# The high and low W1 parts of a tile's expert fetched by DMA into a ring of four, in place of two VectorE copies

### Which function is being tuned?

```python
# layer 1: x + relu(softmax(leaky(left[:, None] + right[None, :]), where adj) @ layernorm(x))
# layer 2, on xt = layernorm(x), N = 4096 tokens, D = 128, E = 8, H = 512
probs = jax.nn.softmax(xt @ Wr + br, axis=-1)
top_p, top_idx = jax.lax.top_k(probs, 2)
weights = top_p / top_p.sum(axis=-1, keepdims=True)
xn = (xt - mu) * jax.lax.rsqrt(var + LN_EPS)
xe = xn[None, :, :] * ln_g[:, None, :] + ln_b[:, None, :]
h = jax.nn.gelu(jnp.einsum('end,edh->enh', xe, W1) + b1[:, None, :], approximate=False)
y = jnp.einsum('enh,ehd->end', h, W2) + b2[:, None, :]
out = (weights[:, :, None] * sel).sum(axis=1)      # sel: y of the two chosen experts
return x + out
```

### What was edited?

SyncE, after it has issued the rows of a tile, reads the tile's expert from the table and issues two DMAs from SBUF to SBUF, 128 partitions x 2 KB each (256 KB each, 512 KB a tile), into `w1e`, now a ring of four tiles outside the space that it shared with the adjacency ring. A slot is reused once `up` of four tiles earlier is done. VectorE's `fetch_w1` and `first_w1` are gone. SyncE's first rows now also wait until GpSimd has made the last low part of W1 (`w1_split`); before, VectorE waited for that.

```diff
@@ -65,6 +65,7 @@
 UNROLL = 8
 LAST = (NT - 1) // UNROLL
 XS = 4
+WS = 4
 PADS = E * REGION
 SPARE = NT - 2 * N // TR
 
@@ -197,18 +198,19 @@
         gq = sb("tile_gate", [P, UNROLL, 2])
         yo = sb("y_out", [P, UNROLL, 2, D])
         w1_hi = sb("w1_high", [P, E * H])
+        w1_parts = w1_hi[:], w1
+        w1e = sb("w1_of_tile", [P, WS, 2, H])
         taken = sb("tiles_taken_early", [P, 2, E])
 
         with ExitStack() as graph_layer:
             ring = graph_layer.enter_context(nc.sbuf_tensor("adj_ring", [P, RING, IT, JC], FP32))
 
-        w1e = sb("w1_of_tile", [P, 2, 2, H], FP32R)
         hT = sb("hidden_T", [P, 2, HB, TR])
         xs = sb("tile_rows", [P, XS, 2, PW])
         yb = sb("y_biased", [P, 2, 2, D])
         xT_hi = sb("tile_T_high", [P, 2, TR], FP32R)
         xT_lo = sb("tile_T_low", [P, 2, TR], FP32R)
-        sb("rest_of_ring", [P, RING * IT * JC - 2 * 2 * H - 2 * HB * TR - XS * 2 * PW - 2 * 2 * TR - 2 * 2 * D])
+        sb("rest_of_ring", [P, RING * IT * JC - 2 * HB * TR - XS * 2 * PW - 2 * 2 * TR - 2 * 2 * D])
 
 
         QT = T // 4
@@ -247,7 +249,7 @@
         xs_ld = [sem(f"rows_loaded{k}") for k in range(XS)]
         x_turned, xT_sb = sem("x_turned"), sem("xT_sb")
         w1_high, w1_split, x_low = sem("w1_high"), sem("w1_split"), sem("x_low")
-        w1_there, last_var = sem("w1_there"), sem("last_var")
+        w1_ld, last_var = [sem(f"w1_of_tile_loaded{k}") for k in range(WS)], sem("last_var")
         w1_scaled, pads_known = sem("w1_scaled"), sem("pads_known")
         early_out = sem("early_rows_out")
         x_stats, x_norm_ok, xh_first, xh_ok = sem("x_stats"), sem("x_norm_ok"), sem("xh_first"), sem("xh_ok")
@@ -391,7 +393,20 @@
                 at = sp.value_load(table[0:1, 1, bass.ds(UNROLL * h + q, 1)], min_val=0, max_val=PADS + (SPARE - 1) * TR)
                 sp.dma_start(xs[:, q % XS], routed_rows[bass.ds(at, TR)].rearrange("(a p) w -> p a w", p=P)).then_inc(xs_ld[q % XS], 16)
 
-            steps(sp, rows_in, {12: (lambda: pads(0, 3),), 13: (lambda: pads(3, 6),), 14: (lambda: pads(6, E),),
+            def w1_in(h, q):
+
+                if not (isinstance(h, int) and UNROLL * h + q < WS):
+                    sp.wait_ge(h_ps, UNROLL * h + (q + 1 - WS))
+                e = sp.value_load(table[0:1, 0, bass.ds(UNROLL * h + q, 1)], min_val=0, max_val=E - 1)
+                for part in range(2):
+                    sp.dma_start(w1e[:, q % WS, part], w1_parts[part][:, bass.ds(e * H, H)]).then_inc(w1_ld[q % WS], 16)
+
+            def tile_in(h, q):
+                rows_in(h, q)
+                w1_in(h, q)
+
+            sp.wait_ge(w1_split, E)
+            steps(sp, tile_in, {12: (lambda: pads(0, 3),), 13: (lambda: pads(3, 6),), 14: (lambda: pads(6, E),),
                                 EARLY: (all_rows_out,)})
 
             def piece_in(n):
@@ -541,7 +556,7 @@
             def low_w1(e):
                 at = slice(e * H, (e + 1) * H)
                 pool.wait_ge(w1_high, e + 1)
-                nc.gpsimd.tensor_tensor(w1[:, at], w1[:, at], w1_hi[:, at], ALU.subtract).then_inc(w1_split, 1)
+                nc.gpsimd.tensor_tensor(w1[:, at].bitcast(FP32R), w1[:, at], w1_hi[:, at], ALU.subtract).then_inc(w1_split, 1)
 
             def last_power(k):
 
@@ -1106,8 +1121,6 @@
                         dve.wait_ge(p_free, B + 1 - DEEP)
                     nc.vector.scalar_tensor_tensor(pbuf[:, b % DEEP], beta_row[:, g % 2], wv[:, b:b + 1],
                                                    turned_mask(b), ALU.max, ALU.mult).then_inc(masked, 1)
-                    if g == G - 1 and b == 29:
-                        first_w1()
 
             dve.wait_ge(v_ready, 2)
 
@@ -1148,14 +1161,6 @@
                 dve.wait_ge(table_ok, 2)
 
 
-            def fetch_w1(h, q):
-
-                e = dve.value_load(table[0:1, 0, bass.ds(UNROLL * h + q, 1)], min_val=0, max_val=E - 1)
-                if not (isinstance(h, int) and UNROLL * h + q < 2):
-                    dve.wait_ge(h_ps, UNROLL * h + (q - 1))
-                nc.vector.tensor_copy(w1e[:, q % 2, 0], w1_hi[:, bass.ds(e * H, H)])
-                nc.vector.tensor_copy(w1e[:, q % 2, 1], w1[:, bass.ds(e * H, H)]).then_inc(w1_there, 1)
-
             def low_part(h, q):
 
                 dve.wait_ge(xT_sb, UNROLL * h + (q + 1))
@@ -1178,20 +1183,14 @@
                 nc.vector.tensor_tensor(yb[:, q % 2], ps[:, psY[q % 2], 0:2 * D].rearrange("p (a d) -> p a d", a=2),
                                         b2_row[:, bass.ds(e * D, D)].unsqueeze(1).broadcast_to([P, 2, D]), ALU.add).then_inc(y_added, 1)
 
-            def first_w1():
-
-                wait_tested(dve, G * C - 1)
-                dve.wait_ge(table_ok, 1)
-                dve.wait_ge(w1_split, E)
-                fetch_w1(0, 0)
-
             for g in range(G):
                 if g == 1:
                     dve.wait_ge(ld_bias, 3 * 16)
                     dve.wait_ge(consts, 10)
                 group(g)
+            wait_tested(dve, G * C - 1)
+            dve.wait_ge(table_ok, 1)
             low_part(0, 0)
-            fetch_w1(0, 1)
             post_sums(G - 1)
             low_part(0, 1)
             last_relu()
@@ -1202,7 +1201,6 @@
                 if exists(h, q - 1):
                     out_y(*shifted(h, q, -1))
                 if exists(h, q + 2):
-                    fetch_w1(*shifted(h, q, 2))
                     low_part(*shifted(h, q, 2))
 
             def serve(*at):
@@ -1350,7 +1348,7 @@
 
             def up(h, q):
 
-                pe.wait_ge(w1_there, UNROLL * h + (q + 1))
+                pe.wait_ge(w1_ld[q % WS], 2 * 16 * ((UNROLL // WS) * h + (q // WS + 1)))
                 pe.wait_ge(x_low, UNROLL * h + (q + 1))
                 if not (isinstance(h, int) and UNROLL * h + q < 2):
                     pe.wait_ge(h_gelu, UNROLL * h + (q - 1))
@@ -1359,7 +1357,7 @@
                 for j in range(HB):
                     at = ps[:, psH + 2 * ((q + 1) % 2) + j // 2, (j % 2) * TR:(j % 2 + 1) * TR]
                     for n, (part, rows) in enumerate(((0, xT_hi), (0, xT_lo), (1, xT_hi))):
-                        last = nc.tensor.matmul(at, w1e[:, q % 2, part, j * P:(j + 1) * P], rows[:, q % 2],
+                        last = nc.tensor.matmul(at, w1e[:, q % WS, part, j * P:(j + 1) * P].bitcast(FP32R), rows[:, q % 2],
                                                 start=(n == 0), stop=(n == 2))
                 last.then_inc(h_ps, 1)
```

### What did one profiled run look like?

How to read it: one execution, slowest core, us unless ns; L and a number is a source line. 1 busy time by engine, 2 the same in 40 slices (tenths; PEclk the granted TensorE clock), 3 DMA queues, 4 the chain that set the end, 5 groups by cost and what they waited for, 6 DMA issues and landing times.

```text
span 463.9 us, 11645 instructions
## 1 busy us (share of the span) xinstructions
PE 427.1 (92%) x3736; PEld 423.3 (91%) x3737; DVE 340.8 (73%) x1048; ACT 303.9 (66%) x585; POOL 240.6 (52%) x435
## 2 busy tenths in 40 slices
PE   2689999999999999999999999999998999999940
PEld 1679999999999999999999999999998999999940
DVE  0999889799787687688788799788775545545562
ACT  1269984964775965794984973347975777777730
POOL 4136213164266064464464464468378887676670
PEclk9769999999999999999999999999998999999995
DMA  7999999999897899788887860213154333223746
GB/s 240 401 386 355 341 379 256 370 347 356 273 311 245 273 331 350 265 235 292 272 246 278 272 211 19 47 45 84 50 143 124 92 88 90 77 75 86 249 156 232
DMA packets 62966, 103.69 MB, mean 224 GB/s; under 512 B 6464, under 2 KB 20448, under 8 KB 62912
## 3 DMA queue, kind: packets, MB, share of 16 engines
q1 hardware_dynamic: 57344, 92.94, 61.7%
q0 software_dynamic: 4848, 9.94, 6.4%
q10 hardware_dynamic: 720, 0.13, 0.2%
HBM read 89.51 MB, written 13.48 MB: 222 GB/s over the span
## 4 chain that ended last, share of the span: by engine, by line
PE 82%; DVE 5%; DMA 4%; issue 2%; ACT 2%; SPq 2%; POOL 2%; ACTq 0%; DVEq 0%; POOLq 0%
PE psum L1301 48%; PE psum L1403 13%; PE psum L1362 10%; PE psum L1285 6%; DVE products L828 2%; PE psum L1348 2%; DMA w_left_right<-in_L_gnn_w_left 2%; PE psum L1316 1%; PE psum L1339 1%; DMA adj_ring<-results 1%; POOL results L581 1%; SPq L376 1%; PE psum L1310 1%; DMA tile_rows<-routed_rows 1%; ACT x_norm_aug L672 1%
## 5 line engine op out<-in xcount | busy, mean ns | idle before, releaser
L1301 PE MATMUL psum<-x_norm_aug,p_buf 128*128 128x129 f32 x2048 | 247.1, 277 | 0.3 <-DVE p_buf L1107 0.3
L1301 PEld LDWEIGHTS psum<-x_norm_aug,p_buf 128*128 128x128 f32 x2048 | 237.4, 193 | 0.7 <-DVE p_buf L1107 0.6
L1107 DVE SCALAR_TENSOR_TENSOR p_buf<-beta_row,right_weight,psum 128x512 f32<-128x512 f32 x256 | 186.2, 743 | 26.3 <-PE psum L1301 20.6
L597 ACT ACTIVATE mask_ring<-adj_ring 128x1024 uint8<-128x1024 f32 x126 | 123.8, 1044 | 2.7 <-DMA adj_ring<-in_adj 2.7
L581 POOL DMA_INDIRECT results<-y_out,tile_dest x78 | 78.6, 1007 | 20.1 <-issue 17.2
L1403 PE MATMUL psum<-wide,hidden_T 128*128 x624 | 77.6, 278 | 1.0 <-ACT hidden_T L749 0.9
L1403 PEld LDWEIGHTS psum<-wide,hidden_T 128*128 128x128 f32 x624 | 74.3, 195 | 1.6 <-issue 1.6
L503 POOL DMA_INDIRECT routed_rows<-payload,slot x64 | 63.6, 994 | 19.0 <-issue 18.6
L749 ACT ACTIVATE hidden_T<-psum,ln_and_b_columns 128x256 f32<-128x256 f32 x156 | 61.3, 477 | 16.0 <-PE psum L1362 15.6
L1362 PE MATMUL psum<-tile_T_high,w_of_tile 128*128 128x256 f32 x312 | 64.9, 291 | 0.0
L1362 PEld LDWEIGHTS psum<-tile_T_high,w_of_tile 128*128 128x128 f32 x312 | 50.6, 188 | 0.0
(11 more groups left out here) (206 smaller groups left out, 420.5 us busy)
## 6 DMA issues: line engine op xcount, KB each, us to landing
adj_ring<-in_adj SPq DMA_DIRECT2D x64, 1024.0 KB, 9.4
tile_rows<-routed_rows SPq DMA_DIRECT2D x39, 130.0 KB
wide<-in_L_gnn_context SPq DMA_DIRECT2D x8, 512.0 KB, 9.0
x_rows<-in_x SPq DMA_DIRECT2D x4, 512.0 KB, 12.5
wide<-in_L_ffn_W SPq DMA_DIRECT2D x1, 2048.0 KB, 15.1
x_norm_aug<-results SPq DMA_DIRECT2D x4, 512.0 KB, 6.0
left_row<-left_rows SPq DMA_DIRECT2D x7, 256.0 KB, 8.8
results<-y_out,tile_dest POOLq DMA_INDIRECT x78
```

Source lines behind the costliest of these rows:

```text
L597: last = nc.scalar.activation(mring[:, n % RING, at], ring[:, n % RING, at], ACT.Sign)
L1107: nc.vector.scalar_tensor_tensor(pbuf[:, b % DEEP], beta_row[:, g % 2], wv[:, b:b + 1], turned_mask(b), ALU.max, ALU.mult).then_inc(masked, 1)
L1301: last = nc.tensor.matmul(at, pbuf[:, b % DEEP, i * P:(i + 1) * P], xh[:, b], start=(b == 0 and i % 2 == 0), stop=(b == NB - 1), skip_grou ...
```

### How long did it take before?

| | before |
|---|---|
| median of three runs, us | 465.8 |
| the profiled execution's own time, us | 466.1 |
| its span, us | 463.9 |
| TensorE busy, us (share of the span) | 427.1 (92%) |
| VectorE busy, us (share) | 340.8 (73%) |
| the W1 copy of L1156, count and mean ns | 39, 440 |
| TensorE's waits on p_buf of VectorE, whole run, us | 0.3 |
| TensorE's waits on tile_rows by DMA, whole run, us (times; longest) | 2.2 (2; 1.8) |
| issue of one tile_rows transfer on SyncE, ns | 378 |
| granted clock of TensorE, 340 to 350 us and 350 to 360 us | 1.00 and 0.83 |

### Did it help?

Slower: a run takes 2.4% more time than it did.

The changed kernel takes 476.84 us (median of four runs, 475.16 to 477.27) against 465.75 us before: ratio 1.0242, 95% interval 1.0212 to 1.0272. It is 11.1 us slower by the medians. The profiled execution has a span of 474.6 us, 10.7 us more than before.

A forecast was written before the change was run, and what follows sets the result against it. The prediction took TensorE to bound the expert tiles. Its terms, -0.3 + 0.4 + 0.5 + 1.0 - 0.6 = +1.0 us, gave 466.8 us, with a range of 463.4 to 471 us.

The forecast's parts named there:

- TensorE bounds the steady tiles: Steady expert tiles: TensorE busy 10.00 of 10 us, VectorE 5.22, so taking 39 pairs of copies off VectorE gains nothing.
- rows still come in time: Steady stretch: the DMA share goes from 0.32 to about 0.8, and the tiles' rows are still not late.
- 1.7 us for the W1 issues: SyncE's queue at tile 12: one table read and two issues added, estimated as 1.26 + 0.4 us.
- Behind the padding blocks +0.4 and +0.5 us: Tile 13's rows: 1.7 us of W1 issues against 1.3 won, +0.4; tile 14's rows behind tile 13's W1, +0.5.
- the prediction's way to a faster kernel: Row counts come 4 us earlier, TensorE never waits for tile 13: 462.5 us; chance of over 0.5% faster 0.2.
- Rows of tile 13 land 1 us later for the traffic: Between 340 and 350 us: DMA share from 0.59 to nearly 1, tile 13's 3.21 us transfer grows by about 1.
- The DMA engines have room for 512 KB a tile: Steady stretch: 512 KB cost about 1.6 us of the DMA engines a tile, their share reaching about 0.8.
- The seam gives back 0.3 us: At the seam: a copy ahead of the last p_buf blocks goes, where TensorE waits 0.3 us: -0.3.
- VectorE's lighter load: Between 330 and 340 us: less VectorE work gives back an estimated 0.6 us.
- The wait for the last low W1 part: At the first rows: waiting for this part moves them by some 6 us, covered by their slack.

### Why was the prediction wrong?

It said 466.8 us, no change of note, with a range of 463.4 to 471 us; measured were 476.84. The main cause of the 11.1 us is SyncE's time. The change adds a table read and two DMA issues a tile, 2.0 us, to an engine that had all transfers to issue, and the bytes of these issues lengthen its next table read from 0.273 to 0.535 us. Its round became 3.52 us where TensorE needs 3.42 us a tile, and its waits for a free slot of the ring of rows, 75.5 us in all before, shrank to 0.5 us. Four kernels show it, each beside the kernel before, run along with it:

- With VectorE's copies put back in place of SyncE's issues, the new ring kept: 465.84 us beside 464.77 (ratio 1.0024), and SyncE's waits for a slot are back at 75.8 us.
- With the copies kept and the issues added at 8 KB each: 470.86 us beside 464.53 (ratio 1.0111).
- With the same bytes in one issue a tile: 469.57 us beside 464.53 (ratio 1.0102).
- With two issues of half the bytes, half of W1 left out: 469.07 us beside 464.77 (ratio 1.0101).

The steps of the prediction, one by one:

- **TensorE bounds the steady tiles, so taking the copies away is worth nothing there.** Right for VectorE: tiles 1 to 11 take 35.33 us, before 35.25. What failed is that SyncE's added time was put at nothing in the steady tiles ("rows still come in time"). The prediction had 1.7 us for the W1 issues and 1.26 us for a tile's rows, which is 3.0 us, and did not set that sum beside the tile's 3.42 us. Set beside it, it would still have left 0.4 us to catch up with. Measured it is 2.0 + 1.5 = 3.5 us, as both terms were too small, that of the rows by the longer table read. Tiles 15 to 38 took 2.2 us more. The bound changed engines, and SyncE had no spare left to catch up after a delay. This is the step that failed.
- **Behind the padding blocks +0.4 and +0.5 us for the rows of tiles 13 and 14.** The place was right, the size was not: tiles 11 to 15 took 3.9 us more (21.74 against 17.88). The row counts were indeed ready sooner: 1.0 us sooner if the timeline is shifted by the 0.9 us that this trace runs late there (336.33 against 336.48 us). That is not the 4 us of the prediction's way to a faster kernel, and SyncE could not use it. It was still issuing tile 11's rows and W1, and read the first padding address at 338.91 us, before at 336.66. W1 of tile 11 was missing from the sum, next to W1 of tiles 12 and 13. The time from the row counts to the issue of tile 13's rows shows it, whatever TensorE's clock was: 10.25 us before and 9.7 with the copies put back; 11.8 with 8 KB issues, 12.8 with one issue of all bytes; 13.9 us in the kernel after, and 14.2 with two issues of half the bytes.
- **Rows of tile 13 land 1 us later for the traffic.** Wrong in direction: from issue to TensorE they took 2.41 us, before 3.26. The DMA share rose to 0.67, not to 1. By the Trainium skill ("DMA: Bandwidth & Descriptors", Issuing engines are not separate DMA queues) the issuing engines share the same 16 DMA engines, and the time to initiate is "usually small relative to the DMA itself"; here an issue takes 0.50 us whether it moves 8 KB or 256 KB, and these issues and the reads between them, not the transfers, set the round that TensorE waited for.
- **The DMA engines have room for 512 KB a tile.** Right as to the room: 0.70 busy in the steady stretch. But the bytes cost something else: SyncE's table read behind them took 0.535 us in place of 0.273, which is what lifted the round from just under 3.42 us to above it. With half the bytes the read took 0.343 us, the mean round 3.35 us, and tiles 15 to 38 were 0.2 us from what they took before.
- **The seam gives back 0.3 us.** Right in kind: TensorE's wait ahead of the last p_buf blocks is gone, and from tile 0's rows to tile 1's it takes 2.01 us, before 2.71: 0.7 us, where the prediction had 0.3. The traces of all kernels agree, 2.00 to 2.01 us without the copies and 2.70 to 2.72 with them. Between 330 and 340 us VectorE's lighter load gave back nothing: TensorE waits 0.61 us there, before 0.65, as ScalarE released it both times; the prediction had 0.6 us.
- **The wait for the last low W1 part moves the first rows by some 6 us, which their slack covers.** Right: SyncE issues them at 298.14 us, before at 290.70, and TensorE has no wait for them.
- **The tail was not in the sum.** SyncE issues the loads of the results after its last W1 issue, at 443.47 us in place of 430.60. VectorE has the first summing of them ahead of the last tiles' bias, so TensorE stood for 3.48 us and the stage from tile 38 to the end grew by 3.7 us. With that summing moved behind the last tile the end took 26.44 us in place of 30.52, and the kernel 472.42 us beside 464.53, against 476.84 beside 465.75 without the move.

The stages of the trace add up: 0.8 + 0.1 + 3.9 + 2.2 + 3.7 = 10.7 us. The first, start to tile 1, says nothing: over the seven traces it varies by 3.1 us and does not follow the change. Two things are not settled. With the copies back in the new ring about 1 us stays (ratio 1.0024, 1.0005 to 1.0044); 0.3 us of it is that TensorE's tiles are 3.43 us apart in place of 3.42, and no run tells what the rest is, nor whether the place of the ring or the rounding of the low part causes it. And the padding stretch varies by about 2 us from trace to trace of like work, with TensorE's clock: granted 0.66 from 350 to 355 us in the trace before, after a wait of 1.83 us, and 1.00 in that of the copies put back, after 0.95 us. So how the 3.9 us of that stretch divide between issues and bytes is not shown.

### What carries over to other kernels?

An engine that only issues transfers has a round like any other: add up its table reads and issues for a tile and set them beside the bounding engine's time for a tile, as here 3.5 against 3.42 us. By the Trainium skill ("Perfetto Trace Analysis", What "DMA-bound" means) one way to be bound by DMA is the issuing engine's sequencer, seen as a track solid with DMA slices; here the slices are 1.4 us of a 3.5 us round, and table reads and register steps between them fill the rest, so the slices alone would not have shown it. Look also for the waits of that engine: as long as it waits for a free buffer it has time to spare, and when those waits are gone it may be the bound, as here. One issue in place of two, with the same bytes, and half the bytes in two issues gave back the same here (469.57 and 469.07 us), and the first of them leaves nothing out. Whatever stands behind the loop in the same queue starts as late as the loop ends.

### What did the runs show of the hardware?

- The time that SyncE takes to issue a DMA is the same from 8 to 256 KB: median 0.500 us for 8 KB, 0.497 us for 128 KB and for 256 KB. One of 512 KB that covers two stretches of each partition takes 0.635 us; no run tells whether by its bytes or by the second stretch.
- SyncE's read of a table entry in SBUF behind the two W1 issues grows with their bytes: median 0.273, 0.343 and 0.535 us behind issues of 8, 128 and 256 KB. Behind one issue of 512 KB the first read takes 0.295 us and the second, behind the issue of the rows, 0.493 us. Whether the read waits for DMA traffic at the memory or in SyncE's own path was not tried.
- 20 MB of copies from SBUF to SBUF did not slow TensorE's tiles measurably: between waits they follow each other 3.43 us apart, before 3.42, and 3.43 with the copies on VectorE in the same ring too.
